# The order of attention's stages on TensorE, the splitting of the first inner weight tiles, and the loading of GELU's table, in a one-layer transformer kernel

**Trace summary.** The page is one execution under the profiler, slowest core; times in us unless marked ns, Lnnn a source line. Parts: engine busy times, 40 slices in busy tenths (PEclk is TensorE's granted clock), DMA queues, the critical chain, the costliest instruction groups (busy, mean ns, idle before and its releaser), DMA issues. The chain is left out here.

```text
span 1734.7 us, 32887 instructions
## 1 busy us (share of the span) xinstructions
PE 1633.3 (94%) x11552; PEld 1416.4 (82%) x11552; DVE 790.4 (46%) x2378; ACT 739.7 (43%) x2039; POOL 660.4 (38%) x895
## 2 busy tenths in 40 slices
PE   0889699999999999999999979999999999999998
PEld 0889688888988888898888868888888888888886
DVE  8996356766556666655676531112111111111111
ACT  5662255555555555555565532222222222222221
POOL 2886245545455544545554479302010101111110
PEclk9999899999999999999999999999999999999999
DMA  2343212222221222222122154202020101010000
GB/s 55 114 129 120 71 34 67 67 69 60 70 58 54 67 67 71 59 71 57 55 65 67 49 166 144 73 0 73 0 73 0 72 1 56 17 38 34 26 23 24
DMA packets 101413, 104.75 MB, mean 60 GB/s; under 512 B 17056, under 2 KB 75296, under 8 KB 101280
## 3 DMA queue, kind: packets, MB, share of 16 engines
q1 hardware_dynamic: 84000, 89.92, 16.8%
q10 hardware_dynamic: 17280, 13.11, 2.6%
HBM read 44.24 MB, written 33.55 MB: 45 GB/s over the span
## 5 line engine op out<-in xcount | busy, mean ns | idle before, releaser
L1233 DVE TENSOR_TENSOR wlo<-g_raw,whi 128x512 fp32r<-128x512 f32 x128 | 100.3, 784 | 544.7 <-ACT whi L1220 544.7
L1217 ACT ACTIVATE g_raw<-up_bank,b 128x512 f32<-128x512 f32 x128 | 88.2, 689 | 513.2 <-PE up_bank L584 513.2
L1026 PE MATMUL shared<-xt_hi,whi 128*128 128x256 f32 x896 | 278.2, 311 | 1.8 <-DVE xt_lo L974 1.5
L818 POOL TENSOR_SCALAR probs<-probs,recips 128x128 f32<-128x128 f32 (+1 forms) x512 | 209.6, 423 | 161.4 <-DVE recips L1007 161.4
L897 ACT ACTIVATE probs<-probs,neg_max 128x128 f32<-128x128 f32 (+1 forms) x512 | 227.4, 447 | 87.2 <-DVE neg_max L1002 85.2
L1028 PE MATMUL shared<-xt_hi,wlo 128*128 128x256 f32 x896 | 250.5, 280 | 0.0
L1027 PE MATMUL shared<-xt_lo,whi 128*128 128x256 f32 x896 | 250.2, 279 | 0.0
L1026 PEld LDWEIGHTS shared<-xt_hi,whi 128*128 128x128 f32 x896 | 169.1, 189 | 14.6 <-DVE q_work L958 7.0
L568 POOL TENSOR_TENSOR wlo<-h_sb,whi 128x512 fp32r<-128x512 f32 x14 | 18.0, 1305 | 409.7 <-ACT whi L574 409.7
L1002 DVE CUSTOM_DVE_ANT_0 probs<-up_bank,mask 128x128 f32<-128x128 f32 (+1 forms) x512 | 160.3, 350 | 28.4 <-PE up_bank L1104 25.0
L805 POOL TENSOR_TENSOR q_work<-q_work 128x512 f32<-128x512 f32 x64 | 82.1, 1282 | 238.0 <-DVE q_work L958 238.0
(11 more groups left out here) (180 smaller groups left out, 3548.7 us busy)
## 6 DMA issues: line engine op xcount, KB each, us to landing
q_t<-q_work SPq DMA_DIRECT2D x768, 32.0 KB, 1.9
mixed<-ystage SPq DMA_DIRECT2D x32, 256.0 KB, 2.1
h_dram<-h_sb SPq DMA_DIRECT2D x16, 512.0 KB, 2.8
x_dram<-x_t SPq DMA_DIRECT2D x16, 512.0 KB, 3.3
res<-h_dram SPq DMA_DIRECT2D x8, 1024.0 KB, 5.7
out<-res SPq DMA_DIRECT2D x32, 256.0 KB, 2.1
h_sb<-mixed ACTq DMA_DIRECT2D x30, 256.0 KB, 3.5
wraw<-weights ACTq DMA_DIRECT2D x10, 512.0 KB, 4.5
```

The lines of the kernel that those rows point to most:

```text
L818: ins = pool.tensor_scalar(probs[:, n % RING, cols], probs[:, n % RING, cols], recips[:, n, t:t + 1], 1.0, ALU.mult, ALU.mult)
L1026: pe.matmul(out, lh, rh, start=first and n == 0, stop=False)
```

**Starting point.**

| what | value |
|---|---|
| time, median of 3 runs | 1740.44 us (1738.36 to 1742.17) |
| the profiled execution | 1736.48 us, span 1734.7 us |
| PE busy | 1633.3 us (94%) |
| DVE, ACT, POOL busy | 790.4, 739.7, 660.4 us |
| DMA | mean 60 GB/s |

**Reference program.**

```python
h = _L0_tok_ref(x, ..., 512)                       # (16, 256, 512)
h = h + _L0_attn_ref(_layernorm(h), Wq, Wdkv, Wkr, Wukv, Wo)
h = h + _L0_ffn_ref(_layernorm(h), proj1, proj1_bias, proj2, proj2_bias, gate_w)

# attention, for each of 16 sequences
q_nope, q_rope = split((x @ Wq).reshape(B, S, 16, 32 + 64))
c_kv = x @ Wdkv                                    # (S, 128)
k_nope, v = split((c_kv @ Wukv).reshape(B, S, 16, 32 + 32))
q_rope, k_rope = rope(q_rope), rope(x @ Wkr)       # k_rope is shared by the heads
scores = (q_nope @ k_nope.T + q_rope @ k_rope.T) * scale, causal
out = softmax(scores) @ v
return out.reshape(B, S, 512) @ Wo

# feed-forward
h = gelu(x @ proj1.T + proj1_bias)
out = h @ proj2.T + proj2_bias
```

**Change tried.**

`attention_order` gets two places for fill in each step, one ahead of PT and one behind it. PV is no longer placed by a rule: it stands in the fill table, behind PT, and PV of the first, third and last four heads comes one step later than before (step 11, 19 and 23 instead of 10, 18 and 22), PV of the second in the same step. The two halves of the WO, QR and QN projections stand in one step, and most of them side by side. The second KN moves from the step STEPS to step 21. The copies of the transposed probabilities of eight heads instead of ten are ScalarE's, the others VectorE's. GpSimd splits two more half-pairs of the inner weights in attention's last walk, and ScalarE loads GELU's table as its last instruction of attention.

```diff
--- before.py
+++ after.py
@@ -585,56 +585,47 @@
         last.then_inc(self.up_done, 1)
 
 
-PT_ACT = (0, 1, 2, 4, 8, 9, 12, 13, 14, 15)
+PT_ACT = (0, 1, 2, 5, 9, 13, 14, 15)
 PT_LAG = 5
 EARLY = 3
 STEPS = HEADS + PT_LAG + 2
+
 FILL = {
-    3: [("LOAD", 1, 0), ("WO/", -1, 0)],
-    4: [("WO", -1, 0)],
-    5: [("WO/", -1, 1), ("LNS", 1, 0)],
-    6: [("WO", -1, 1), ("LN2S", -1, 0), ("LNR", 1, 0)],
-    7: [("QR/", 0, 3), ("LNN", 1, 0), ("LN2R", -1, 0)],
-    8: [("QR", 0, 3), ("LN2N", -1, 0)],
-    9: [("XT", 1, 0)],
-    10: [("XT", 1, 1)],
-    11: [("X2T", -1, 0)],
-    12: [("X2T", -1, 1)],
-    13: [("QR/", 1, 0)],
-    15: [("QR", 1, 0)],
-    16: [("CKV", 1, 0)],
-    17: [("KR", 1, 0)],
-    18: [("QN/", 1, 0), ("KRX", 1, 0)],
-    19: [("QN", 1, 0), ("V", 1, 0)],
-    20: [("KN", 1, 0), ("QN/", 1, 1)],
-    21: [("QN", 1, 1), ("V", 1, 1)],
-    22: [("QR/", 1, 1)],
-    STEPS: [("QR", 1, 1), ("KN", 1, 1)],
-    STEPS + 1: [("QR/", 1, 2)],
-    STEPS + 2: [("QR", 1, 2)],
+    3: ([("LOAD", 1, 0), ("WO/", -1, 0), ("WO", -1, 0)], []),
+    5: ([("WO/", -1, 1), ("LNS", 1, 0)], [("WO", -1, 1)]),
+    6: ([], [("LNR", 1, 0), ("LN2S", -1, 0)]),
+    7: ([("LNN", 1, 0), ("QR/", 0, 3)], [("QR", 0, 3)]),
+    8: ([], [("XT", 1, 0), ("LN2R", -1, 0)]),
+    10: ([("XT", 1, 1)], []),
+    11: ([], [("LN2N", -1, 0), ("PV", 0, 0)]),
+    12: ([("QR/", 1, 0)], [("QR", 1, 0)]),
+    13: ([], [("CKV", 1, 0), ("X2T", -1, 0)]),
+    14: ([("X2T", -1, 1)], [("PV", 0, 1)]),
+    17: ([("QN/", 1, 0), ("QN", 1, 0)], [("KR", 1, 0)]),
+    18: ([("KRX", 1, 0)], []),
+    19: ([("V", 1, 0)], [("PV", 0, 2)]),
+    20: ([], [("KN", 1, 0), ("QN/", 1, 1)]),
+    21: ([("QN", 1, 1)], [("V", 1, 1), ("KN", 1, 1)]),
+    STEPS: ([], [("PV", 0, 3), ("QR/", 1, 1), ("QR", 1, 1)]),
+    STEPS + 2: ([], [("QR/", 1, 2), ("QR", 1, 2)]),
 }
 
 
 def attention_order(fill):
-    def head_stages(step, ahead):
-
-        before, after = [], []
-        if 1 <= step <= HEADS:
-            before.append(("S", ahead, step - 1))
-        if 2 <= step <= HEADS + 1:
-            before.append(("EXP", ahead, step - 2))
-        if 3 <= step <= HEADS + 2:
-            before.insert(0, ("REC", ahead, step - 3))
-        if step >= PT_LAG + 5 and (step - PT_LAG - 1) % 4 == 0:
-            after.append(("PV", ahead, (step - PT_LAG - 1) // 4 - 1))
-        if PT_LAG + 1 <= step <= HEADS + PT_LAG:
-            after.append(("PT", ahead, step - PT_LAG - 1))
-        return before, after
-
     order = []
     for step in range(EARLY, STEPS + EARLY):
-        before, after = head_stages(step, 0) if step < STEPS else head_stages(step - STEPS, 1)
-        order += before + fill.get(step, []) + after
+        head, ahead = (step, 0) if step < STEPS else (step - STEPS, 1)
+        middle, after = fill.get(step, ([], []))
+        if 3 <= head <= HEADS + 2:
+            order.append(("REC", ahead, head - 3))
+        if 1 <= head <= HEADS:
+            order.append(("S", ahead, head - 1))
+        if 2 <= head <= HEADS + 1:
+            order.append(("EXP", ahead, head - 2))
+        order += middle
+        if PT_LAG + 1 <= head <= HEADS + PT_LAG:
+            order.append(("PT", ahead, head - PT_LAG - 1))
+        order += after
     return order
 
 
@@ -823,7 +814,9 @@
                         wait(pool, done["QN"], b, 2, 2)
                         ffn.split_weights(pool, 0, 0)
                         ffn.split_weights(pool, 0, 1)
-                        ffn.split_weights(pool, 1, 0)
+                        for part in range(2):
+                            ffn.split_weights(pool, 1, part)
+                        ffn.split_weights(pool, 2, 0)
                 if stage == "KRX":
 
                     wait(pool, kr_read, b, 1, 1)
@@ -910,6 +903,7 @@
                         wait(act, done["QN"], b, 2, 2)
                         ffn.round_x(act, 0)
 
+            act.preload_act_table_set("gelu_and_others")
 
         @block.vector
         def _(dve):
@@ -1197,8 +1191,8 @@
                 for t in range(NT):
                     pool.tensor_tensor(res[:, t, :], res[:, t, :], b2[:], ALU.add).then_inc(res_biased, 1)
 
-            ffn.split_weights(pool, 1, 1)
-            for m in range(2, NM):
+            ffn.split_weights(pool, 2, 1)
+            for m in range(RAW, NM):
                 for part in range(2):
                     ffn.split_weights(pool, m, part)
             pool.wait_ge(bias_in, 32)
```

**Forecast.** The prediction took TensorE to bound attention. It summed 18 us for the value products' wait, 5 us for changes of kind and 2 us for the tail to 25 us, less 5 us for new waits: 1720 us, range 1709 to 1733 us.

**Outcome.** The edit saved 1.6% of the run time.

| | before | after |
|---|---|---|
| time, median | 1740.57 us | 1712.82 us (1711.55 to 1714.05) |
| ratio, 95% interval | | 0.9842 (0.983 to 0.9854) |
| the profiled execution, its span | 1736.48, 1734.7 us | 1714.05, 1712.3 us |
| PE busy | 1633.3 us (94%) | 1629.6 us (95%) |

The change takes 27.7 us (25.4 to 29.6) off.

What follows compares the result with a forecast made beforehand.

Steps and rivals of the forecast that it cites:

- Main cause: Attention: TensorE's wait ahead of value products, 1.15 us once a sequence, vanishes when they come a step later: 18 us.
- changes between float32 and float32r work: Attention: each costs about 0.08 us; runs of float32r work fall from about 18 to 14 a sequence: 5 us.
- The tail: End of attention: TensorE waits for the first GELU, no longer 6.00 us for weight splits: 2 us, perhaps 3.
- the splits: End of attention: GpSimd's 7.87 us of idle time takes two added weight splits without delay: 2 us.
- the table: End of attention: GELU's table load, 1.28 us, lies between the blocks either way, so counted as nothing.
- the clock: End of attention: might raise the tail's gain from 2 us to perhaps 3 us.
- The deduction for new waits: Attention: less even steps, two more VectorE copies a sequence and a shared bank wanted early: 5 us taken off.

**Why the prediction was right in time and direction, and wrong in part of its terms.**

The forecast was 1720 us, 1709 to 1733; measured were 1712.82 us, 27.7 us less than before.

**Main cause.** Before, TensorE waited once in each of 16 sequences for VectorE, ahead of the value products of the first four heads: 18.1 us in the trace (two waits at other value products of the last sequence bring the view's line to 19.4 us in 18 waits), and none of these is left after. With nothing but these products moved a step later the old kernel fell from 1740.5 to 1725.8 us. The forecast named this wait and its reason rightly: the products start 0.10 us after VectorE's copy of the fourth head's probabilities, and VectorE comes to it late, from a projection's rotation and a layer norm.

**Its size.** The forecast put it at 18 us. The move alone brought 14.8 us, since 0.35 us a sequence came back around the scores: 0.21 us in a wait for GpSimd's normalised rows ahead of a layer norm's transposes, and most of the rest as a slower start of the scores that now follow value products. It also credited the later place alone. With the products put back in their old place in the new kernel, the time rose by only 7.8 us and the wait was 0.46 us: in the new order TensorE has one more pair of scores to do in that stretch, 0.65 us, and VectorE no longer has 0.87 us of layer norm operations in it, which makes room for that pair. Either measure takes more than half of the wait away; they don't add up.

**The step that failed: changes between float32 and float32r work.** The forecast counted 0.08 us for each of 4 fewer changes a sequence, 5 us in all, since a first float32r matmul takes 0.20 us from start to start and the next 0.12. The count was right: in the traces a sequence has 18 runs of float32r work before and 14 after, though of the eight pairs of halves in the change only four stand side by side and one lies across two steps. The price was wrong. With the halves of the projections put side by side in the old kernel, besides its first value products late, a sequence has 7 fewer changes; its period grew by 2.00 us where new waits account for 2.12, a gain of about 0.12 us where the forecast's 0.08 us makes 0.56. The 0.08 us is time of the float32 instruction ahead. The starts in the changed kernel show it:

```profile
575.57 0.60 PE L1098 MATMUL up_bank<-k_t,q_t 96*128 96x256 f32 x2
576.00 0.49 PE L1106 MATMUL pt_bank<-ident,probs 128*128 128x128 f32 x3
...
577.54 0.60 PE L1098 MATMUL up_bank<-k_t,q_t 96*128 96x256 f32 x2
577.78 0.47 PE L1020 MATMUL shared<-xt_hi,whi 128*128 128x256 f32 x1
578.09 0.28 PE L1021 MATMUL shared<-xt_lo,whi 128*128 128x256 f32 x1
578.20 0.28 PE L1022 MATMUL shared<-xt_hi,wlo 128*128 128x256 f32 x1
```

Scores followed by float32 transposes: 576.00 - 575.57 = 0.43 us. Scores followed by a projection: 0.24 us to its first matmul, then 0.31 us to its second instead of 0.12, an excess of 0.19; 0.24 + 0.19 is 0.43 us again. For three transposes it is 0.33 us to the next work either way (0.25 + 0.08 ahead of a projection). The first float32r matmul is recorded as started while its predecessor still streams. Of the Trainium skill, the page FP8 and Floating Point Precision, section TensorE Precision Notes, has float32 go through the array in four passes. By the starts here it is 0.43 us for 256 columns in float32 and 0.12 us in float32r, 3.6 times, which comes near it.

**What stood in its place.** A wait that no list of waits shows: the third tile of the query projection whose outcome is rotated (QR in the diff) wanted a shared bank from which VectorE was still rotating the second tile, 0.37 us a sequence. With the second tile of the key projection (KN) moved from between these two to ahead of both, the wait went, and the period fell by 0.26 us, about 4 us in all; the change moves that KN too.

**The tail.** This is the two more half-pairs of weights that GpSimd splits inside attention, and GELU's table loaded there. The forecast gave the splits 2 us and the table nothing. The traces give 3.0 us: the gap ahead of TensorE's first inner product of the next block falls from 7.2 to 4.2 us, and with these edits alone on the old kernel it is 4.3 us and the time 4.1 us (2.4 to 5.6) shorter. The splits are 2 us of it and the table 1 us, as read from the traces; the two weren't run apart. Before, these rows stood ahead of the load:

```profile
1016.86 1.19 PE L1065 MATMUL shared<-ident,xn 128*128 128x128 f32 x8
1017.50 1.18 ACT L891 ACTIVATE x_t<-shared 128x512 f32<-128x512 f32 x2 [2.85 <-PE shared L1065]
```

From the end of ScalarE's last copy of attention to the start of the first GELU it was 2.65 us before (1017.50 + 1.18 to 1021.33) and is 1.65 us after (998.22 + 1.20 to 1001.07), because most of the 1.28 us load now runs while the block ends. So the step that put the table at nothing, since the load lies between the blocks either way, failed too. The Trainium skill, page ScalarE: Activation LUTs, section What ACT_TABLE_LOAD costs, gives about 1283 ns for a load and about 1380 ns for a drain besides. The trace agrees on the load; no row here shows the drain, and after the change the load starts 0.02 us behind the last copy.

The forecast also left room for 1 us from the clock, which didn't come. Before, TensorE had stood still for 6.00 us, and from 1024 to 1028 us its granted clock was 0.51, the lower of its two levels (1.2 GHz). After, it had stood still for 3.03 us; its clock was 1.00 from 1001.8 to 1003 us, but 0.54 from there to 1006 us. At the lower level the products start 0.43 us apart, at the higher 0.23 us. From the block's first product to the 25th it is 7.37 us before and 7.20 us after.

**The deduction for new waits.** The forecast took 5 us off for them. In the changed kernel the list of PE's waits for 300 to 980 us is empty. By the starts the scores' first halves take 0.2 us more a sequence than before, 3.5 us in all, but nearly all of it is the 0.10 us of scores right behind value products, which stand there twice a sequence now; no new wait of the size that the forecast took off shows. That the sum came out only 7 us too high is in part luck: its 5 us for changes of kind that cost next to nothing happened to stand where the unforeseen bank wait, about 4 us, belonged.

**What stays open.** The old kernel with the three waits mended by small edits (products late, second KN early, the tail) took 1720.4 us, 7.6 us more than the changed one. In their two traces the difference is 5.6 us: 2.9 us by the period, 2.8 us in the first sequence, 0.6 us in the last, 1.1 us behind attention (8.35 us and not 7.20 to the feed-forward block's 25th product, with the lower clock from its start), less 1.8 us ahead of attention. The parts beside the period are of the size by which executions differ: two kernels with the same order of attention differ by 3.2 us in the first sequence. What makes up the period's part wasn't settled. The split of the copies between ScalarE and VectorE wasn't tried by itself.

**What to carry to other kernels.**

When one engine is 98% busy, as TensorE in attention before, look for the wait that recurs once a round, and follow the engine it waits for back through its queue: moving the consumer later and clearing that queue are two cures for the same wait, so don't add their gains. Read what a change between kinds of work costs from the sum of two start-to-start distances, with both neighbours, and compare it with the same instruction ahead of its own kind. Filling between a producer and its consumer can be worth more than tidy grouping: with the halves put side by side, and the filling ahead of later value products thereby taken away, the kernel took 28.6 us longer.

**What the runs showed of the hardware that was not expected.**

A float32r matmul is recorded as started up to 0.19 us before the float32 matmul ahead of it has finished streaming, so its own long first interval is next to no cost (behind scores and transposes, the two that were measured). The same modelled ends hide real waits: the 0.37 us at the shared bank stood in no list of waits. And "issue" as the releaser of PE was in truth a copy by VectorE that ended 0.10 us earlier, in the two kernels whose timelines were read there. Scores and transposes right behind value products take longer: the scores' first halves 0.325 instead of 0.223 us, three transposes 0.38 instead of 0.33 us. And the lower clock behind a wait isn't certain: with the value products put back early in the changed kernel, TensorE waited 3.0 us for the first GELU as well, yet its granted clock was 1.00 for the next 4.2 us, and the 25th product came after 5.59 us and not 7.20.
